# The first filter as native fp32 products on two 64-row tiles of TensorE's array

## The chip, the core and the metric

The kernel runs on one core of a Trainium2 chip. Its time is the device time of one execution in microseconds; that of the kernel before is the median of three runs.

## What is computed

64 graphs (B) of 128 nodes (N) each go through one message-passing layer with continuous filters; everything is fp32.

```
h = relu(layernorm(x))
g[b,i,j,:]  = exp(coeff * (adj[b,i,j] - offsets)^2)        # 64 offsets
hf[b,i,j,:] = ssp(W1 g + b1)         # first filter, 64 -> 128;  ssp(v) = softplus(v) - ln 2
Wf[b,i,j,:] = (W2 hf + b2) * adj * adj                     # second filter, 128 -> 128
y[b,i,:]    = sum over j of (Wa h)[b,j,:] * Wf[b,i,j,:]
out = x + Wd2 ssp(Wd1 y + bd1) + bd2
```

The two filters run over every pair (i, j), 1,048,576 of them, and are nearly all of the work.

## The kernel before

A tile is 8 rows i of one graph, so 1024 pairs; a graph has 16 tiles (TILES), and 1024 tiles run in all, in a loop over graphs (b) with the 16 steps (n) written out; t = 16 b + n. The order on each engine is the order of the code, and semaphores tie the engines together.

**Data.** Distances come by DMA, repeated on 64 partitions, so that each partition has one of the 64 offsets. The lower 64 partitions hold 512 of a tile's pairs (half u = 0), the upper 64 the other 512 (u = 1). ScalarE computes the square (L506) and the exponential (L512) of two tiles at a time into gauss, which has four buffers of 512 columns: 64 rows for one half, 64 for the other.

**First filter before (filter1, L589).** The product is 64 rows deep. The kernel fills the other 64 with a second part of the same number: fp32r is a shorter format, whose products leave one record each in the profile. VectorE writes the high part (split_high, L400, one cast of 64 x 512 for each half) and the low part of half 0 (split_low, L406, gauss minus high), GpSimd the low part of half 1 (L270). High and low stand in parts[:, buf, u, :] on one set of 64 partitions each. The weights w1_sb are stacked twice over the 128 partitions and split in the same way (w1_high, w1_low; the profile calls them w_high and w_low). Four products of 128 rows and 512 columns make a tile: w1_high with start for u = 0 and 1, then w1_low added, into z_ps[:, buf, half u].

**The rest of a tile.** ScalarE takes exp of z (L518) and ln (L555) into h. TensorE's filter2 (L601) makes 8 native fp32 products of 128 x 128 into filt_ps, with h as weights and w2_sb moving. VectorE multiplies by rf (messages, L420) into msg. TensorE's add_up (L621) sums over j with columns of a diagonal matrix as weights: 1 to 32 columns, on four column tiles of 32, 8 products a tile. At n = 1 start_sum (L612) opens the sum with a product whose weights, diag, are read with a stride of 33.

**TensorE's order in step n:** slot(b, n), one small product at n = 2, 4, 10, 12 and 14; filter2(t); filter1(t + 2), for the tile two steps ahead; at n = 1 start_sum; at odd n add_up for two tiles. The small products (L628 to L642) and rf (L336) belong to the rest of the layer. Ahead of the loop stand two filter1, the product L666 for a bound on z, and the first rf.

ScalarE does in step n: ln of tile t, at odd n the square for two tiles, exp of tile t + 1, at even n the gaussians for tiles t + 4 and t + 5.

Of the kernel before, what the change touches and what calls it, by code (L numbers as in the profile page):

```python
# [38 lines left out]
HALF = GROUPS * N  # L39
QUARTERS = 4  # L40
QT = TILES // QUARTERS
PAIRS = TILES // 2
CUTOFF = 5.0

# [24 lines left out]

def gnn_kernel(nc, x_t, adj_t, distances, weights, out_t):  # L70
    fp32 = mybir.dt.float32
    bf16 = mybir.dt.bfloat16
    fp32r = mybir.dt.float32r
    ALU = mybir.AluOpType
    ACT = mybir.ActivationFunctionType
    AX = mybir.AxisListType.X
# [2 lines left out]
    with ctx:  # L79
# [23 lines left out]
        wd1_sb, wd2_sb = columns_of("wd1_t"), columns_of("wd2_t")  # L103
        b2_all, bd2_all = columns_of("b2"), columns_of("bd2")
        w1_abs = sb("w1_abs", [P, M])
        w1_high = sb("w1_high", [P, F], fp32r)
        w1_low = sb("w1_low", [P, F], fp32r)
        b1_shift = sb("b1_shift", [P, 1])
        power_col = sb("power_col", [P, 1])
        z_bound = sb("z_bound", [P, 2])  # L110
# [22 lines left out]
        dist_wide = sb("dist_wide", [P, QUARTERS, QT, HALF])  # L133
        sq = sb("sq", [P, 2, 2, HALF])
        gauss = sb("gauss", [P, 4, HALF])
        parts = sb("parts", [P, 2, 2, HALF], fp32r)
        soft = sb("soft", [P, 2, 2 * HALF])
        h = sb("h", [P, 2, 2 * HALF])
        msg = sb("msg", [P, 4, 2, HALF])
# [19 lines left out]
        wide_in = [sem(f"wide_in_{k}") for k in range(QUARTERS)]  # L159
        sq_done = sem("sq_done")  # L160
        gauss_done = sem("gauss_done")
        high_done = sem("high_done")
        low_done = [sem("low_0_done"), sem("low_1_done")]
        z_ready = sem("z_ready")
        exp_done = sem("exp_done")
        clamp_done = sem("clamp_done")
# [80 lines left out]
        @block.gpsimd  # L247
        def _(pool):
            def set_diag(b, q):

                r = ROWS // QUARTERS
                to = diag[:, :].rearrange("p (c r s) -> p c r s", c=GROUPS, r=ROWS)[:, :, q * r:(q + 1) * r, 0]
                a = adj_sb[:, b % 2, :].rearrange("p (c r) -> p c r", c=GROUPS)[:, :, q * r:(q + 1) * r]
                nc.gpsimd.tensor_tensor(to, a, a, ALU.mult).then_inc(diag_set, 1)  # L254

            def norm_help(b):

                nc.gpsimd.tensor_tensor(x_bd2[:, b % 4, :], x_sb[:, b % 2, :], bd2_all[:, :], ALU.add)

                pool.wait_ge(var_ready, b + 1)  # L260
                nc.gpsimd.tensor_tensor(rstd[:, :], var_eps[:, :], power_col[:, :], ALU.pow).then_inc(rstd_done, 1)  # L261

            def rf_by_b2(b, count):
                pool.wait_ge(slot_done, count)
                nc.gpsimd.tensor_tensor(rf_b2[:, :], rf[:, b % 2, :], b2_all[:, :], ALU.mult).then_inc(rf_b2_done, 1)  # L265

            def split_low(tile, n, buf):

                pool.wait_ge(high_done, 2 * tile + 2)
                nc.gpsimd.tensor_tensor(parts[0:M, buf, 1, :], gauss[M:2 * M, n % 4, :],  # L270
                                        parts[M:2 * M, buf, 1, :].bitcast(fp32), ALU.subtract).then_inc(low_done[1], 1)

            nc.gpsimd.memset(diag[:, :], 0.0).then_inc(diag_zeroed, 1)
            pool.wait_ge(batch_in, LOADS)
            pool.wait_ge(weights_in, WEIGHTS)
            pool.wait_ge(cleared, 3)
            norm_help(0)
            pool.wait_ge(diag_zeroed, 1)
            for q in range(QUARTERS):
                set_diag(0, q)  # L280
            pool.drain()
            for tile, buf in ((0, 0), (1, 1), (2, 0)):
                split_low(tile, tile, buf)
            pool.drain()
            rf_by_b2(0, FIRST_SLOTS)
            pool.drain()
            with pool.Fori(0, B) as b:
                for n in range(TILES):
                    split_low(TILES * b + n + 3, n + 3, (n + 1) % 2)
                    others = n in (STEP_LOADED, SLOT_RF + 1, *QUARTER_STEPS)  # L290
                    if others:
                        pool.drain()
                    if n == STEP_LOADED:

                        pool.wait_ge(batch_in, LOADS * (b + 2))
                        norm_help(b + 1)
                    if n == SLOT_RF + 1:
                        rf_by_b2(b + 1, slot_count(b, SLOT_RF))
                    if n in QUARTER_STEPS:
                        q = QUARTER_STEPS.index(n)  # L300

                        pool.wait_ge(summed, MSG_CREDIT + 2 * TILES * b + 2 * QT * (q + 1))
                        set_diag(b + 1, q)
                    if others:
                        pool.drain()

        @block.vector
        def _(dve):
# [82 lines left out]
                dve.wait_ge(exp_done, tile + 1)  # L391
                nc.vector.tensor_scalar(soft[:, buf, :], soft[:, buf, :], EXP_CEILING, None, ALU.min).then_inc(clamp_done, 1)

            def split_high(b, n):


                dve.wait_ge(gauss_done, PAIRS * b + n // 2 + 1)
                for u in range(2):
                    own_half = slice(u * M, (u + 1) * M)
                    nc.vector.tensor_copy(parts[own_half, n % 2, u, :], gauss[own_half, n % 4, :]).then_inc(high_done, 1)  # L400

            def split_low(tile, n):


                dve.wait_ge(high_done, 2 * tile + 1)
                nc.vector.tensor_tensor(parts[M:2 * M, n % 2, 0, :], gauss[0:M, n % 4, :],  # L406
                                        parts[0:M, n % 2, 0, :].bitcast(fp32), ALU.subtract).then_inc(low_done[0], 1)

            def messages(t, b, n):

                buf = n % 4
                slot(b, n)

                dve.wait_ge(z_ready, t + 2)
                split_high(b, n + 3)
                for u in range(2):

                    dve.wait_ge(filt_ready, 2 * t + u + 1)
                    dve.wait_ge(summed, 2 * t + u + 1)
                    nc.vector.tensor_tensor(msg[:, buf, u, :].rearrange("p (c f) -> p c f", c=GROUPS),  # L420
                                            filt_ps[:, u, :].rearrange("p (c f) -> p c f", c=GROUPS),
                                            rf[:, b % 2, None, :].broadcast_to([P, GROUPS, F]),
                                            ALU.mult).then_inc(msg_done, 1)
# [15 lines left out]
            norm_stats(0)  # L439
            dve.wait_ge(weights_in, WEIGHTS)  # L440

            own(nc.vector.tensor_copy(w1_high[:, :], w1_sb[:, :]))
            own(nc.vector.tensor_tensor(w1_low[:, :], w1_sb[:, :], w1_high[:, :].bitcast(fp32), ALU.subtract))

            own(nc.vector.scalar_tensor_tensor(out=w1_abs[:, :], in0=w1_nat[:, :], scalar=-1.0, in1=w1_nat[:, :],
                                               op0=ALU.mult, op1=ALU.max))
            own(nc.vector.scalar_tensor_tensor(out=z_bound[:, 1:2], in0=b1_col[:, :], scalar=-1.0, in1=b1_col[:, :],
# [4 lines left out]
            dve.wait_ge(bound_row, 1)  # L452
            own(nc.vector.tensor_reduce(z_most[:, :], bound_ps, AX, ALU.max))
            nc.vector.tensor_scalar(z_safe[:, :], z_most[:, :], SAFE_Z, None, ALU.is_le).then_inc(flag_set, 1)
            split_high(0, 0)
            split_low(0, 0)
            normalise(0)
            split_high(0, 1)
            split_low(1, 1)
            take_x(first_ps, 1)  # L460
            take_rf(0, first_ps, 2)

            dve.wait_ge(z_ready, 1)
            split_high(0, 2)
            split_low(2, 2)
            dve.wait_ge(flag_set, 1)
            safe = dve.value_load(z_safe[0:1, 0:1], min_val=0, max_val=1)
            with dve.If(safe > 0):
                with dve.Fori(0, B) as b:
                    for n in range(TILES):  # L470
                        t = b * TILES + n
                        messages(t, b, n)
                        split_low(t + 3, n + 3)
                        between(b, n)
                    take_sum(b)
            with dve.Else():
                clamp(0, 0)
                with dve.Fori(0, B) as b:
                    for n in range(TILES):
                        t = b * TILES + n  # L480
                        buf = n % 2

                        dve.wait_ge(ln_done, t + 1)
                        nc.vector.scalar_tensor_tensor(out=h[:, buf, :], in0=z_ps[:, buf, :], scalar=b1_shift[:, 0:1],
                                                       in1=soft[:, buf, :], op0=ALU.add, op1=ALU.max).then_inc(h_done, 1)
                        clamp(t + 1, 1 - buf)
                        messages(t, b, n)
                        split_low(t + 3, n + 3)
                        between(b, n)
                    take_sum(b)  # L490

# [87 lines left out]

        @block.tensor  # L580
        def _(pe):
            def filter1(tile, buf):

                for w, first in ((w1_high, True), (w1_low, False)):
                    for u in range(2):
                        if first:

                            pe.wait_ge(low_done[u], tile + 1)
                        last = nc.tensor.matmul(z_ps[:, buf, u * HALF:(u + 1) * HALF], w[:, :], parts[:, buf, u, :],  # L589
                                                start=first, stop=not first)  # L590
                last.then_inc(z_ready, 1)

            def filter2(t, buf):
# [72 lines left out]
            nc.tensor.matmul(bound_ps, z_bound[:, 0:1], ident[:, :], start=True, stop=True).then_inc(bound_row, 1)  # L666
            filter1(0, 0)
            transpose_x(0, first_ps)
            filter1(1, 1)

            pe.wait_ge(slot_done, 1)
            project(first_ps)
# [3 lines left out]
            with pe.Fori(0, B) as b:  # L676
                for n in range(TILES):
# [2 lines left out]
                    slot(b, n)  # L680
                    filter2(t, buf)

                    filter1(t + 2, buf)
                    if n == 1:
                        start_sum(b)
                    if n % 2 == 1:
# [39 lines left out]
```

## Time and profile before

| | us |
|---|---|
| median of 3 runs | 3498.27 |
| lowest, highest | 3497.09, 3498.33 |
| span of the profiled execution | 3495.5 |
| TensorE busy | 3472.2 |
| ScalarE busy | 3178.2 |
| VectorE busy | 3090.5 |
| GpSimd busy | 1539.8 |

PE is a TensorE product, PEld its weight load, DVE VectorE, ACT ScalarE, POOL GpSimd. A product may leave one record in the profile or two. Records overlap, since a product's tail runs beside the next one, so the price of a record is the distance from its start to the next start, not its length.

### The profile page before, as it was taken

The page shows a single profiled execution, that of the slowest core. Times are in us where ns is not written, and L with a number is a line of the kernel's source. Part 1 is how long each engine was busy: PE and PEld are TensorE (multiplying, and loading weights), DVE is VectorE, ACT ScalarE, POOL GpSimd, SP SyncE. Part 2 cuts the span into 40 slices and gives each one's busy share as a digit, 9 for nine tenths or more (in the row PEclk, how much of TensorE's full clock was granted, in tenths as well). Part 3 has the DMA queues.
Part 4 walks back from the last instruction along what each step waited for, and adds up shares of the span by engine and source line. Part 5 has one row for each costly group of instructions (what it writes and reads, how often), then busy time and mean ns, then how long its engine had stood idle before and what let it go on. Part 6 is the DMA issues. An engine that isn't in the chain of part 4 may idle for free.

```text
span 3495.5 us, 105411 instructions
## 1 busy us (share of the span) xinstructions
PE 3472.2 (99%) x37522; PEld 3050.4 (87%) x37522; DVE 3090.5 (88%) x5920; ACT 3178.2 (91%) x3209; POOL 1539.8 (44%) x1487
## 2 busy tenths in 40 slices
PE   8999999999999999999999999999999999999999
PEld 6888888888888888888888888888888888888887
DVE  7888888888888888888888888888888888888888
ACT  8999999999999999999999999999999999999998
POOL 4444444444444444444444444444444444444443
PEclk9999999999999999999999999999999999999999
DMA  5333333343333333333333333333333333333331
GB/s 132 76 75 89 87 76 76 78 91 82 75 81 83 87 76 75 89 85 77 76 77 91 83 75 79 83 89 76 75 89 84 79 76 76 89 86 75 77 84 42
DMA packets 69372, 283.99 MB, mean 81 GB/s; under 512 B 11376, under 2 KB 36208, under 8 KB 36336
## 3 DMA queue, kind: packets, MB, share of 16 engines
q1 hardware_dynamic: 69360, 283.85, 35.8%
q8 instruction: 5, 0.08, 0.0%
q14 instruction: 7, 0.06, 0.0%
HBM read 279.61 MB, written 4.19 MB: 81 GB/s over the span
## 4 chain that ended last, share of the span: by engine, by line
PE 99%; DVE 0%; DMA 0%; issue 0%; SPq 0%; POOL 0%; DVEq 0%; ACT 0%
PE filt_ps L601 53%; PE z_ps L589 27%; PE y_ps L621 15%; PE slot_ps L642 1%; PE slot_ps L631 1%; PE slot_ps L638 1%; PE y_ps L612 1%; PE slot_ps L628 0%; PE slot_ps L635 0%; DMA weights_sb<-weights 0%; DVE parts L400 0%; POOL parts L270 0%; DVE xn L327 0%; SPq L205 0%; DVE parts L406 0%
## 5 line engine op out<-in xcount | busy, mean ns | idle before, releaser
L270 POOL TENSOR_TENSOR parts<-gauss,parts 64x512 fp32r<-64x512 f32 x1027 | 1330.3, 1295 | 1724.3 <-DVE parts L400 1724.3
L601 PEld LDWEIGHTS filt_ps<-weights_sb,h 128*128 128x128 f32 x16384 | 1954.9, 192 | 85.6 <-issue 40.7
L601 PE MATMUL filt_ps<-weights_sb,h 128*128 128x128 f32 x16384 | 2014.4, 276 | 1.4 <-DVE rf L336 0.7
L518 ACT ACTIVATE soft<-z_ps,weights_sb 128x1024 f32<-128x1024 f32 x1025 | 1140.2, 1112 | 285.0 <-PE z_ps L589 268.8
L420 DVE TENSOR_TENSOR msg<-filt_ps,rf 128x512 f32<-128x512 f32 x2048 | 1342.8, 687 | 47.8 <-PE filt_ps L601 12.8
L555 ACT ACTIVATE h<-soft 128x1024 f32<-128x1024 f32 x1024 | 1077.5, 1052 | 12.2
L400 DVE CAST parts<-gauss 64x512 fp32r<-64x512 f32 x2054 | 864.0, 421 | 66.5 <-issue 18.1
L406 DVE TENSOR_TENSOR parts<-gauss,parts 64x512 fp32r<-64x512 f32 x1027 | 709.3, 691 | 32.1
L589 PE MATMUL z_ps<-parts,w_high 128*128 128x512 f32 x2052 | 731.1, 437 | 2.9 <-DVE parts L406 2.1
L589 PE MATMUL z_ps<-parts,w_low 128*128 128x512 f32 x2052 | 643.4, 395 | 0.0
L506 ACT ACTIVATE sq<-dist_wide,weights_sb 128x1024 f32<-128x1024 f32 x515 | 587.7, 1141 | 8.5 <-DMA weights_sb<-weights 8.0
L621 PEld LDWEIGHTS y_ps<-msg,diag 128*1 128x1 f32 (+7 forms) x16384 | 401.3, 96 | 173.3 <-issue 116.4
L621 PE MATMUL y_ps<-msg,diag 128*1 128x128 f32 (+7 forms) x16384 | 546.3, 274 | 0.0
L512 ACT ACTIVATE gauss<-sq 128x1024 f32<-128x1024 f32 x514 | 538.6, 1048 | 0.1
L589 PEld LDWEIGHTS z_ps<-parts,w_low 128*128 128x128 f32 x2052 | 385.5, 188 | 90.8
L589 PEld LDWEIGHTS z_ps<-parts,w_high 128*128 128x128 f32 x2052 | 312.2, 192 | 5.0 <-DVE parts L406 3.0
L254 POOL TENSOR_TENSOR diag<-adj_sb 128x32 f32 (+1 forms) x260 | 83.5, 322 | 129.1 <-PE y_ps L621 67.7
L361 DVE TENSOR_TENSOR out_sb<-slot_ps,x_bd 128x128 f32<-128x128 f32 x65 | 18.9, 291 | 57.8 <-PE slot_ps L642 57.8
L261 POOL TENSOR_TENSOR rstd<-var_eps,power_col 128x1 f32<-128x1 f32 x65 | 49.2, 758 | 33.8 <-DVE var_eps L322 33.8
L340 DVE COPY yt<-slot_ps 128x128 f32<-128x128 f32 x65 | 19.0, 292 | 50.4 <-PE slot_ps L628 47.5
L344 DVE TENSOR_SCALAR zd<-slot_ps,weights_sb 128x128 f32<-128x128 f32 x65 | 22.8, 350 | 45.4 <-PE slot_ps L631 45.4
L265 POOL TENSOR_TENSOR rf_b<-rf,weights_sb 128x128 f32<-128x128 f32 x65 | 43.2, 664 | 20.6 <-issue 20.6
(50 smaller groups left out, 513.3 us busy)
## 6 DMA issues: line engine op xcount, KB each, us to landing
dist_wide<-distances SPq DMA_DIRECT2D x516, 512.0 KB, 6.2
x_sb<-x_t SPq DMA_DIRECT2D x65, 64.0 KB, 1.8
adj_sb<-adj_t SPq DMA_DIRECT2D x65, 64.0 KB, 1.8
out_t<-out_sb SPq DMA_DIRECT2D x64, 64.0 KB, 1.6
weights_sb<-weights SPq DMA_DIRECT2D x1, 545.5 KB, 6.8
```

The lines of the kernel that those rows point to most:

```text
L254: nc.gpsimd.tensor_tensor(to, a, a, ALU.mult).then_inc(diag_set, 1)
L270: nc.gpsimd.tensor_tensor(parts[0:M, buf, 1, :], gauss[M:2 * M, n % 4, :], parts[M:2 * M, buf, 1, :].bitcast(fp32), ALU.subtract).then_inc ...
L400: nc.vector.tensor_copy(parts[own_half, n % 2, u, :], gauss[own_half, n % 4, :]).then_inc(high_done, 1)
L406: nc.vector.tensor_tensor(parts[M:2 * M, n % 2, 0, :], gauss[0:M, n % 4, :], parts[0:M, n % 2, 0, :].bitcast(fp32), ALU.subtract).then_inc ...
L420: nc.vector.tensor_tensor(msg[:, buf, u, :].rearrange("p (c f) -> p c f", c=GROUPS), filt_ps[:, u, :].rearrange("p (c f) -> p c f", c=GROUPS),
L506: nc.scalar.activation(sq[:, n // 2 % 2, :, :], dist_wide[:, k, n % QT:n % QT + 2, :], ACT.Square, bias=offs_col[:, 0:1]).then_inc(sq_done, 1)
L512: nc.scalar.activation(gauss[:, n % 4:n % 4 + 2, :], sq[:, n // 2 % 2, :, :], ACT.Exp, scale=COEFF).then_inc(gauss_done, 1)
L518: nc.scalar.activation(soft[:, buf, :], z_ps[:, buf, :], ACT.Exp, bias=b1_col[:, 0:1]).then_inc(exp_done, 1)
L555: nc.scalar.activation(h[:, buf, :], soft[:, buf, :], ACT.Ln, bias=0.5, scale=0.5).then_inc(h_done, 1)
L589: last = nc.tensor.matmul(z_ps[:, buf, u * HALF:(u + 1) * HALF], w[:, :], parts[:, buf, u, :], start=first, stop=not first)
L601: last = nc.tensor.matmul(filt_ps[:, u, c * F:(c + 1) * F], h[:, buf, k:k + N], w2_sb[:, :], start=True, stop=True)
L621: last = nc.tensor.matmul(y_ps[c * ROWS:c * ROWS + row + 1, 0:F], diag[:, columns:columns + row + 1], msg[:, n % 4, u, c * F:(c + 1) * F], ...
```

## The change

filter1 no longer works on split parts. It multiplies gauss itself, as native fp32, with w1_sb itself. For each half u it uses only the 64 partitions on which that half's gaussians stand, which puts the product on the lower or the upper 64 rows of the array, a tile of 64 x 128. Each half's 512 columns are cut in two (SPLIT = 2), and the four products alternate between the two tiles: lower, upper, lower, upper. Each is a sum of its own (start and stop), the two halves in different banks of z_ps.

Gone are parts, w1_high, w1_low, split_high and split_low on VectorE and GpSimd, the semaphores high_done and low_done, VectorE's wait for z_ready, and GpSimd's drains between splits and other work. filter1 now waits for gauss_done.

```diff
-            def filter1(tile, buf):
-
-                for w, first in ((w1_high, True), (w1_low, False)):
+            def filter1(b, n):
+
+                pe.wait_ge(gauss_done, PAIRS * b + n // 2 + 1)
+                for q in range(SPLIT):
                     for u in range(2):
-                        if first:
-
-                            pe.wait_ge(low_done[u], tile + 1)
-                        last = nc.tensor.matmul(z_ps[:, buf, u * HALF:(u + 1) * HALF], w[:, :], parts[:, buf, u, :],
-                                                start=first, stop=not first)
+                        rows = slice(u * M, (u + 1) * M)
+                        part = slice(q * (HALF // SPLIT), (q + 1) * (HALF // SPLIT))
+                        last = nc.tensor.matmul(z_ps[:, n % 2, u * HALF + part.start:u * HALF + part.stop],
+                                                w1_sb[rows, :], gauss[rows, n % 4, part], start=True, stop=True)
                 last.then_inc(z_ready, 1)
...
             def messages(t, b, n):
 
                 buf = n % 4
                 slot(b, n)
-
-                dve.wait_ge(z_ready, t + 2)
-                split_high(b, n + 3)
                 for u in range(2):
...
                         messages(t, b, n)
-                        split_low(t + 3, n + 3)
                         between(b, n)
...
             with pool.Fori(0, B) as b:
                 for n in range(TILES):
-                    split_low(TILES * b + n + 3, n + 3, (n + 1) % 2)
-                    others = n in (STEP_LOADED, SLOT_RF + 1, *QUARTER_STEPS)
-                    if others:
-                        pool.drain()
...
-                    filter1(t + 2, buf)
+                    filter1(b, n + 2)
```

TensorE's queue at n = 1 of the loop, before. A row is a product, its output and operands, the columns of its weights by its moving columns, and how many stand together; REGISTER_ALU and ISA rows handle counters and waits.

```order
L601 MATMUL filt_ps<-weights_sb,h 128x128 x4
L588 REGISTER_ALU
L589 MATMUL z_ps<-parts,w_high 128x512 x2
L589 MATMUL z_ps<-parts,w_low 128x512 x2
L608 REGISTER_ALU
L611 REGISTER_ALU
L612 MATMUL y_ps<-rf_b,diag 128x128
L617 REGISTER_ALU
L621 MATMUL y_ps<-msg,diag 1x128 x4
```

And after, with the lines of the changed kernel (L547 is filter2, L535 filter1, L558 start_sum, L567 add_up):

```order
L547 MATMUL filt_ps<-weights_sb,h 128x128 x4
L535 MATMUL z_ps<-gauss,weights_sb 128x256 x4
L554 REGISTER_ALU
L557 REGISTER_ALU
L558 MATMUL y_ps<-rf_b,diag 128x128
L563 REGISTER_ALU
L567 MATMUL y_ps<-msg,diag 1x128 x4
```

Where four products of 512 columns stood between filter2 and the sums, four of 256 columns stand now, at the same place. On VectorE, before, the messages of step 1 and what stands around them:

```order
L397 REGISTER_ALU
L400 CAST parts<-gauss 64x512 x2
L418 ISA
L420 TENSOR_TENSOR msg<-filt_ps,rf 128x512
L418 REGISTER_ALU
L420 TENSOR_TENSOR msg<-filt_ps,rf 128x512
L405 ISA
L406 TENSOR_TENSOR parts<-gauss,parts 64x512
```

And after (L379 are the messages, L316 belongs to the small product of step 2):

```order
L377 ISA
L379 TENSOR_TENSOR msg<-filt_ps,rf 128x512
L377 REGISTER_ALU
L379 TENSOR_TENSOR msg<-filt_ps,rf 128x512
L316 ISA
```

The casts and the subtraction into parts are gone, and nothing stands between the messages of one step and those of the next but the small work of the layer.

## Rows read from the trace of the kernel before

**Rows 1.** The page: busy time of each engine; TensorE's granted clock in 40 slices.
```profile
PE 3472.2 (99%) x37522; PEld 3050.4 (87%) x37522; DVE 3090.5 (88%) x5920; ACT 3178.2 (91%) x3209; POOL 1539.8 (44%) x1487
...
PEclk9999999999999999999999999999999999999999
```

**Rows 2.** The page: the chain that ended last, share of the span by engine, by line.
```profile
PE 99%; DVE 0%; DMA 0%; issue 0%; SPq 0%; POOL 0%; DVEq 0%; ACT 0%
PE filt_ps L601 53%; PE z_ps L589 27%; PE y_ps L621 15%; PE slot_ps L642 1%; PE slot_ps L631 1%; PE slot_ps L638 1%; PE y_ps L612 1%; PE slot_ps L628 0%; PE slot_ps L635 0%; DMA weights_sb<-weights 0%; DVE parts L400 0%; POOL parts L270 0%; DVE xn L327 0%; SPq L205 0%; DVE parts L406 0%
```

**Rows 3.** The page's groups: line engine op out<-in xcount | busy us, mean ns | idle before, releaser.
```profile
L270 POOL TENSOR_TENSOR parts<-gauss,parts 64x512 fp32r<-64x512 f32 x1027 | 1330.3, 1295 | 1724.3 <-DVE parts L400 1724.3
L601 PEld LDWEIGHTS filt_ps<-weights_sb,h 128*128 128x128 f32 x16384 | 1954.9, 192 | 85.6 <-issue 40.7
L601 PE MATMUL filt_ps<-weights_sb,h 128*128 128x128 f32 x16384 | 2014.4, 276 | 1.4 <-DVE rf L336 0.7
L518 ACT ACTIVATE soft<-z_ps,weights_sb 128x1024 f32<-128x1024 f32 x1025 | 1140.2, 1112 | 285.0 <-PE z_ps L589 268.8
...
L555 ACT ACTIVATE h<-soft 128x1024 f32<-128x1024 f32 x1024 | 1077.5, 1052 | 12.2
L400 DVE CAST parts<-gauss 64x512 fp32r<-64x512 f32 x2054 | 864.0, 421 | 66.5 <-issue 18.1
L406 DVE TENSOR_TENSOR parts<-gauss,parts 64x512 fp32r<-64x512 f32 x1027 | 709.3, 691 | 32.1
L589 PE MATMUL z_ps<-parts,w_high 128*128 128x512 f32 x2052 | 731.1, 437 | 2.9 <-DVE parts L406 2.1
...
L621 PE MATMUL y_ps<-msg,diag 128*1 128x128 f32 (+7 forms) x16384 | 546.3, 274 | 0.0
L512 ACT ACTIVATE gauss<-sq 128x1024 f32<-128x1024 f32 x514 | 538.6, 1048 | 0.1
```

**Rows 4.** The chain in order of time, around 2010 and 2025: start us, us, what.
```profile
2006.60 0.92 PE z_ps L589 x4
2007.52 1.78 PE filt_ps L601 x16
2009.31 0.94 PE z_ps L589 x4
2010.24 1.00 PE y_ps L621 x32
...
2024.96 1.98 PE filt_ps L601 x16
```

**Rows 5.** Timeline of TensorE's products in narrow windows: start us, us, line, product, count.
```profile
2023.56 0.40 PE L589 MATMUL z_ps<-parts,w_low 128*128 128x512 f32 x1
2023.88 0.32 PE L621 MATMUL y_ps<-msg,diag 128*29 128x128 f32 x4
...
2024.69 0.27 PE L621 MATMUL y_ps<-msg,diag 128*32 128x128 f32 x1
2024.89 0.38 PE L601 MATMUL filt_ps<-weights_sb,h 128*128 128x128 f32 x1
...
2025.11 0.50 PE L601 MATMUL filt_ps<-weights_sb,h 128*128 128x128 f32 x3
...
2026.67 0.28 PE L601 MATMUL filt_ps<-weights_sb,h 128*128 128x128 f32 x1
...
2027.70 0.27 PE L601 MATMUL filt_ps<-weights_sb,h 128*128 128x128 f32 x1
```

**Rows 6.** The groups by line: the weight loads of L612.
```profile
L612 PEld LDWEIGHTS y_ps<-rf_b,diag 128*128 128x128 f32 x128 | 35.0, 311 | 2.7
```

**Rows 7.** Timeline of the start, ScalarE and TensorE: start us, us, line, instruction.
```profile
14.87 1.15 ACT L506 ACTIVATE sq<-dist_wide,weights_sb 128x1024 f32<-128x1024 f32 x1 [0.50 <-DMA dist_wide<-distances]
...
20.72 2.05 PE L601 MATMUL filt_ps<-weights_sb,h 128*128 128x128 f32 x16 [0.69 <-DVE rf L336]
24.68 0.49 PE L601 MATMUL filt_ps<-weights_sb,h 128*128 128x128 f32 x2 [0.68 <-DVE msg L420]
```

More of the change, by code:

```diff
@@ L41 @@
 QT = TILES // QUARTERS
+SPLIT = 2
 PAIRS = TILES // 2
@@ L71, in gnn_kernel @@
     fp32 = mybir.dt.float32
-    bf16 = mybir.dt.bfloat16
-    fp32r = mybir.dt.float32r
     ALU = mybir.AluOpType
@@ L105, in gnn_kernel @@
         w1_abs = sb("w1_abs", [P, M])
-        w1_high = sb("w1_high", [P, F], fp32r)
-        w1_low = sb("w1_low", [P, F], fp32r)
         b1_shift = sb("b1_shift", [P, 1])
@@ L135, in gnn_kernel @@
         gauss = sb("gauss", [P, 4, HALF])
-        parts = sb("parts", [P, 2, 2, HALF], fp32r)
         soft = sb("soft", [P, 2, 2 * HALF])
@@ L161, in gnn_kernel @@
         gauss_done = sem("gauss_done")
-        high_done = sem("high_done")
-        low_done = [sem("low_0_done"), sem("low_1_done")]
         z_ready = sem("z_ready")
@@ L265, in rf_by_b2 @@
                 nc.gpsimd.tensor_tensor(rf_b2[:, :], rf[:, b % 2, :], b2_all[:, :], ALU.mult).then_inc(rf_b2_done, 1)
[L267 to L271, printed above, removed]
             nc.gpsimd.memset(diag[:, :], 0.0).then_inc(diag_zeroed, 1)
@@ L280, in _ @@
                 set_diag(0, q)
-            pool.drain()
-            for tile, buf in ((0, 0), (1, 1), (2, 0)):
-                split_low(tile, tile, buf)
-            pool.drain()
             rf_by_b2(0, FIRST_SLOTS)
-            pool.drain()
             with pool.Fori(0, B) as b:
                 for n in range(TILES):
-                    split_low(TILES * b + n + 3, n + 3, (n + 1) % 2)
-                    others = n in (STEP_LOADED, SLOT_RF + 1, *QUARTER_STEPS)
-                    if others:
-                        pool.drain()
                     if n == STEP_LOADED:
@@ L303, in _ @@
                         set_diag(b + 1, q)
-                    if others:
-                        pool.drain()
         @block.vector
@@ L392, in clamp @@
                 nc.vector.tensor_scalar(soft[:, buf, :], soft[:, buf, :], EXP_CEILING, None, ALU.min).then_inc(clamp_done, 1)
[L394 to L407, printed above, removed]
             def messages(t, b, n):
@@ L440, in _ @@
             dve.wait_ge(weights_in, WEIGHTS)
-            own(nc.vector.tensor_copy(w1_high[:, :], w1_sb[:, :]))
-            own(nc.vector.tensor_tensor(w1_low[:, :], w1_sb[:, :], w1_high[:, :].bitcast(fp32), ALU.subtract))
             own(nc.vector.scalar_tensor_tensor(out=w1_abs[:, :], in0=w1_nat[:, :], scalar=-1.0, in1=w1_nat[:, :],
@@ L454, in _ @@
             nc.vector.tensor_scalar(z_safe[:, :], z_most[:, :], SAFE_Z, None, ALU.is_le).then_inc(flag_set, 1)
-            split_high(0, 0)
-            split_low(0, 0)
             normalise(0)
-            split_high(0, 1)
-            split_low(1, 1)
             take_x(first_ps, 1)
             take_rf(0, first_ps, 2)
-            dve.wait_ge(z_ready, 1)
-            split_high(0, 2)
-            split_low(2, 2)
             dve.wait_ge(flag_set, 1)
@@ L487, in _ @@
                         messages(t, b, n)
-                        split_low(t + 3, n + 3)
                         between(b, n)
@@ L668, in _ @@
             transpose_x(0, first_ps)
-            filter1(1, 1)
+            filter1(0, 1)
             pe.wait_ge(slot_done, 1)
```

## Prediction

> **What bounds the kernel now.** I read the page's busy shares and slices first, then its chain of work that ended last, then the groups of instructions, and last the timeline of TensorE at the borders between its kinds of work. TensorE is busy for 99% of the span, in every slice, with its clock at full grant [rows 1], and it holds 99% of the chain [rows 2]: filter2 (L601) 53%, filter1 (L589) 27%, the sums into y_ps (L621) 15%. Nobody keeps it waiting: the products of filter1 had 2.9 us of idle ahead of them in the whole run, while ScalarE waited 285 us for z_ps [rows 3]. So time is what TensorE's own queue takes, and work removed from VectorE, GpSimd or ScalarE is worth nothing by itself in the steady part.
>
> The chain in order of time gives the prices of TensorE's work [rows 4]. Sixteen records of filter2 take 1.78 us, 0.111 us each. A native fp32 product leaves two records: 1024 tiles of 8 products are 8192, and the count is 16384 [rows 3]. So one record takes 128 columns in 0.111 us, which is two cycles a column at 2.4 GHz and 4 ns. Four products of filter1, with 512 columns each at one cycle a column, take 0.92 us, 0.23 us each. Eight products of L621 leave 16 records, and 32 records (two tiles' worth) take 1.00 us, where 32 x 0.111 one after the other would be 3.55: they stand on four column tiles, and their first four records start within 0.03 us [rows 5]. Each product's two records follow each other in the queue, and still four products go at once: a tile of the array that is busy doesn't hold up the queue for the other tiles.
>
> **What a change of tile shape costs.** In rows 5 the last record of L621 starts at 2024.69. The first record of filter2 is entered at 2024.89, but the second follows at 2025.11, and in this stream a record takes 0.11, so the first really began at 2025.00. That is 0.31 after the last L621 record, where a stream without a border has 0.11: **0.20 us for the border**. Half of it is a pause before anything of the new shape is issued (2024.89 against 2024.80), the other half is the load of 128 weight columns, which lies open because it can't be fetched ahead. Going in, from filter1 to L621, the pause alone shows: 2023.56 to 2023.88 is 0.32, less 0.23 for the product, 0.09.
>
> **The change, part by part.** *Off the other engines:* 2054 casts and 1027 subtractions of VectorE (864 + 709 us) and 1027 of GpSimd (1330 us) [rows 3]. TensorE in the steady part covers them all, so zero. The new wait of filter1, for gauss, stands on a tile that ScalarE wrote two steps earlier; VectorE waits for z_ready no more. If that cover is wrong, ScalarE is next: it is busy for 3178 us [rows 1], 6.2 us per pair of tiles, against the 6.83 us that TensorE's pair takes now (3495.5 over 512), and more afterwards.
>
> *The products themselves:* now 4 of 512 columns in one pass, 0.92 us. Then 4 native ones of 256 columns, each two records, so 8 records of twice filter2's columns: 2 x 0.111 = 0.221 us. They alternate between the upper and lower 64 rows. If the two run side by side, as the four column tiles do, each has 4 records: 0.885, and 0.007 for the second tile's later start: **0.89 us**. The other bound is filter1's present pace for the same number of array cycles, 4 x 0.23 = 0.92. I take 0.89, as filter2 is the native kind. That is -0.03 x 1024 = -31 us, or zero at the other bound. No row shows two row tiles at once; no overlap at all would be twice that, 1.77.
>
> *The borders:* filter1 now has the shape of filter2, 128 x 128. Then it has 64 x 128 and stands between others. On even steps (8 a batch) filter2, filter1, filter2: two new borders. On odd steps filter1 is followed by L621, where a border stands today as well, so one new border; on step 1 L612 comes behind filter1, in the full shape, and again two are new. In all 64 x (8 x 2 + 7 x 1 + 2) = 1600 new borders. The price is bounded by 0 (if rows can be split without a pause) and 0.20; I take **0.20**, for the only borders in the trace cost that and the new ones end in a load of 128 columns as well. 1600 x 0.20 = +320 us. L612's weights are read with a stride, their load lasts 311 ns against 192 [rows 3, 6]; lying open it adds 0.12 x 64 = +8 us. A check by one step: from the last filter2 record to the next filter2 an even step has 1.03 us now (2026.67 to 2027.70 in rows 5); then 0.11 + 0.20 + 0.89 + 0.20 = 1.40, which is the 2 x 0.20 - 0.03 of this sum.
>
> *Start:* the first filter2 starts at 20.72, held by rf, behind splits of VectorE and GpSimd; the second only at 24.68, held by a message that stood behind splits [rows 7]. Without them ScalarE decides. It is free at about 16.0 (a square from 14.87, 1.15 long, rows 7), then come exp 1.11, Ln 1.05 (first filter2 at 18.2), exp, gaussians 1.05 and Ln of the next tile, 3.2 more [rows 3], so the second starts at 21.4: **-3 us**.
>
> Sum: -31 + 320 + 8 - 3 = +294 us. The profiled execution's span is 3495.5 us, so the span becomes 3790; the median of the runs lies 2.8 above the span, so **3792 us**, slower by 8.4%.
>
> **The rivals.** *No border between row shapes.* If only a change of the column split empties the array, the 320 and the 8 go, and what is left is -31 and -3: 3464 us, faster by 1%. For it: both borders in the trace change the columns, and the new one keeps all 128. Against it: the pause comes at every border in the trace and in both directions. It decides at a price of (31 + 3 - 8) / 1600 = 0.016 us a border; above that the kernel is slower. The Trainium skill, TensorEngine Tiling (Array Packing), Key Properties, states that changing the mode, not just the tile, drains the engine and lists 64 x 128 as a mode of its own; by it this rival falls. The pauses of rows 5 agree with it for columns; no row shows it for rows.
>
> *Half a border.* Either the pause or the open load is spared, 0.10 us each: 3792 - 160 = 3632 us.
>
> *The two tiles overlap only in part.* If the queue stands still whenever the next record's tile is busy, the order (both records of the upper tile, both of the lower) gives five record times for eight: 1.11 instead of 0.89, +226: 4018 us. Against it: the column tiles have the same order of records and go four at once. *Not at all:* 0.885 x 1024 = 906 more, 4698 us. For it: both tiles write all 128 partitions of z_ps at once, which no present product does together with another; the column tiles write different ones.
>
> *Loads within a row tile not hidden.* Three more loads of 0.10 a tile would lie open, +307: 4099 us. Against it: filter2 hides a load of 128 columns under each record and keeps 0.111. The Trainium skill, TensorE: Matmul & The Clock Gate, Part 3, states that a weight load overlaps running matmuls only where their row groups differ, which would make this case the rule; filter2's pace in rows 4, with all records on the same rows, speaks against it, so it gets little.
>
> **Chances.** Full borders with side-by-side tiles 0.70; half a border 0.10; no border 0.08; a border of about 0.02 us, so no difference, 0.01; partial overlap 0.04; open loads 0.02; no overlap 0.05. The forecast alone spans 3760 to 3823: a filter1 of 0.92 adds 31, a border of 0.18 takes 32. The range of 8 in 10 takes in the half border: 3620 to 3830. A measurement of this kernel can tell about 0.2% from no change; faster by more 0.08, within 0.01, slower 0.91.
>
> **What would show it.** In the profile after: 8 records of filter1 a tile, the lower tile's starting within some 10 ns of the upper's, pairs about 0.22 us apart; 0.2 us open before the first and behind the last; filter2's stretch on the chain up from 1.78 to about 1.98 everywhere; filter1's share of the chain over 30%; ScalarE waiting for z_ps far longer than 285 us. Pairs 0.44 us apart would mean no overlap. A filter2 stretch of 1.78 behind filter1 would mean no border, and a span under 3500. I would be wrong too if the clock grant fell in the new pauses, which a mean under 0.99 would show.

## The result, and the profile after

| | median, us | runs |
|---|---|---|
| before | 3498.12 | 4 |
| after | 3752.53 (3751.16 to 3754.48) | 4 |

The ratio is 1.073, with a 95% interval of 1.071 to 1.074: the kernel became 254 us slower. Forecast were 3792 us, 294 more; 40 us of the loss didn't come. The range of 8 in 10, 3620 to 3830, holds the time; the span of the forecast alone, 3760 to 3823, begins 7 us above it.

TensorE stays the bound and stays at full clock, and the other engines are relieved as the diff says. The page of the kernel after, busy time, granted clock and chain (compare rows 1 and 2):

```profile
PE 3729.8 (99%) x41626; PEld 3101.2 (83%) x41626; DVE 1609.2 (43%) x2837; ACT 3200.9 (85%) x3209; POOL 161.9 (4%) x460
...
PEclk9999999999999999999999999999999999999999
...
PE 99%; DMA 0%; issue 0%; ACT 0%; SPq 0%; DVE 0%; ACTq 0%
PE filt_ps L547 52%; PE z_ps L535 29%; PE y_ps L567 14%; PE y_ps L558 1%; PE slot_ps L588 1%; PE slot_ps L577 1%; PE slot_ps L584 1%; PE slot_ps L574 0%; PE slot_ps L581 0%; DMA dist_wide<-distances 0%; SPq L199 0%; ACT soft L464 0%; ACT h L501 0%; SPq L193 0%; ACT sq L452 0%
```

VectorE fell from 88% to 43%, GpSimd from 44% to 4%, and it bought nothing that can be seen here: TensorE has 99% of the chain, as before. The groups of the page after:

```profile
L464 ACT ACTIVATE soft<-z_ps,weights_sb 128x1024 f32<-128x1024 f32 x1025 | 1142.2, 1114 | 516.1 <-PE z_ps L535 511.1
L535 PE MATMUL z_ps<-gauss,weights_sb 64*128 64x256 f32 x8208 | 1165.7, 403 | 0.6 <-ACT gauss L458 0.6
```

The first filter has 8208 records (8 in each of 1026 tiles), and it never waited for gauss: 0.6 us in all. ScalarE's wait for z_ps grew from 285 us [rows 3] to 516. Where the time went is in the chain of the kernel after, in order of time (compare rows 4):

```profile
2020.80 1.98 PE filt_ps L547 x16
2022.78 1.06 PE z_ps L535 x8
2023.85 0.99 PE y_ps L567 x32
2024.84 1.98 PE filt_ps L547 x16
2026.82 1.06 PE z_ps L535 x8
2027.89 1.98 PE filt_ps L547 x16
...
2031.93 0.26 PE slot_ps L581
2032.19 1.79 PE filt_ps L547 x16
```

Three things are to be seen. filter2 takes 1.98 us wherever something of another shape stands ahead of it, where before it took 1.78 behind filter1 and 1.98 only behind the sums. Behind a small product (L581), which has the full shape, it still takes 1.79. The stretch of the first filter went from 0.92 or 0.94 us to 1.06. The sums are as they were, 0.99. At step 1 the chain shows the strided load too. The product that opens the sum had 0.34 us before and has 0.65 after:

```profile
2030.59 0.34 PE y_ps L612 x2
```

```profile
2001.66 0.65 PE y_ps L558 x2
```

The inside of one first filter, from the timeline of TensorE's products in narrow windows of the kernel after:

```profile
2005.07 0.27 PE L547 MATMUL filt_ps<-weights_sb,h 128*128 128x128 f32 x1
2005.28 0.49 PE L535 MATMUL z_ps<-gauss,weights_sb 64*128 64x256 f32 x2
...
2005.60 0.38 PE L535 MATMUL z_ps<-gauss,weights_sb 64*128 64x256 f32 x2
...
2005.81 0.38 PE L535 MATMUL z_ps<-gauss,weights_sb 64*128 64x256 f32 x2
...
2006.04 0.38 PE L535 MATMUL z_ps<-gauss,weights_sb 64*128 64x256 f32 x1
2006.34 0.38 PE L547 MATMUL filt_ps<-weights_sb,h 128*128 128x128 f32 x1
...
2006.56 0.39 PE L547 MATMUL filt_ps<-weights_sb,h 128*128 128x128 f32 x2
```

Records start in pairs, one on each tile. The last filter2 record starts at 2005.07 and would be followed by the next at 2005.18; the first pair is entered at 2005.28, a pause of 0.10. The second pair comes 0.32 later instead of 0.22: the open load of 128 columns. Then the pairs are 0.22 apart (2005.60, 2005.81). The last record starts at 2006.04, needs 0.22, and filter2 is entered at 2006.34, 0.08 late. Its second record follows after 0.22 instead of 0.11, the open load again. So a first filter between two filter2 has a border on each side, and between them four pairs at 0.216 us.

The weight loads show why part of a border is an open load. Before, filter2's first load behind a first filter began at 2027.48, 0.22 us ahead of its product at 2027.70 [rows 5]. After, the first load of filter1 begins at 2005.28, together with its product:

```profile
2027.48 0.64 PEld L601 LDWEIGHTS filt_ps<-weights_sb,h 128*128 128x128 f32 x4
```

```profile
2005.28 0.73 PEld L535 LDWEIGHTS z_ps<-gauss,weights_sb 64*128 64x128 f32 x8
```

At the start, the first two filter2 begin at 17.95 and 21.00 us instead of 20.72 and 24.68 [rows 7], as the timeline of the kernel after shows:

```profile
17.95 2.05 PE L547 MATMUL filt_ps<-weights_sb,h 128*128 128x128 f32 x16 [0.80 <-ACT h L501]
...
21.00 1.27 PE L547 MATMUL filt_ps<-weights_sb,h 128*128 128x128 f32 x9
```

### The profile page after: what moved, and what is told of

Same layout as the page of the kernel before. It is cut to its first block, busy times and chain, and to the rows that moved or that the text cites. A ratio compares the mean times of both kernels' runs of the same rounds, so it can differ in the third digit from the quotient of the medians.

```text
span 3749.4 us, 106817 instructions
## 1 busy us (share of the span) xinstructions
PE 3729.8 (99%) x41626; PEld 3101.2 (83%) x41626; DVE 1609.2 (43%) x2837; ACT 3200.9 (85%) x3209; POOL 161.9 (4%) x460
## 4 chain that ended last, share of the span: by engine, by line
PE 99%; DMA 0%; issue 0%; ACT 0%; SPq 0%; DVE 0%; ACTq 0%
PE filt_ps L547 52%; PE z_ps L535 29%; PE y_ps L567 14%; PE y_ps L558 1%; PE slot_ps L588 1%; PE slot_ps L577 1%; PE slot_ps L584 1%; PE slot_ps L574 0%; PE slot_ps L581 0%; DMA dist_wide<-distances 0%; SPq L199 0%; ACT soft L464 0%; ACT h L501 0%; SPq L193 0%; ACT sq L452 0%
## 5 line engine op out<-in xcount | busy, mean ns | idle before, releaser
L547 PEld LDWEIGHTS filt_ps<-weights_sb,h 128*128 128x128 f32 x16384 | 1914.6, 192 | 210.4 <-DVE msg L379 169.6
L547 PE MATMUL filt_ps<-weights_sb,h 128*128 128x128 f32 x16384 | 2068.2, 279 | 0.8 <-ACT h L501 0.8
L379 DVE TENSOR_TENSOR msg<-filt_ps,rf 128x512 f32<-128x512 f32 x2048 | 1416.8, 692 | 1418.4 <-PE filt_ps L547 1417.3
L535 PE MATMUL z_ps<-gauss,weights_sb 64*128 64x256 f32 x8208 | 1165.7, 403 | 0.6 <-ACT gauss L458 0.6
L535 PEld LDWEIGHTS z_ps<-gauss,weights_sb 64*128 64x128 f32 x8208 | 707.2, 186 | 170.7 <-ACT gauss L458 1.1
L567 PE MATMUL y_ps<-msg,diag 128*1 128x128 f32 (+7 forms) x16384 | 546.4, 274 | 0.0
L567 PEld LDWEIGHTS y_ps<-msg,diag 128*1 128x1 f32 (+7 forms) x16384 | 401.4, 96 | 157.8 <-DVE msg L379 148.4
L313 DVE COPY rf<-slot_ps 128x128 f32 x64 | 18.7, 292 | 107.7 <-PE slot_ps L584 107.7
L309 DVE TENSOR_SCALAR xnt<-slot_ps 128x128 f32<-128x128 f32 x64 | 18.7, 292 | 104.3 <-PE slot_ps L581 104.3
L558 PEld LDWEIGHTS y_ps<-rf_b,diag 128*128 128x128 f32 x128 | 34.2, 315 | 21.2 <-issue 21.2
L558 PE MATMUL y_ps<-rf_b,diag 128*128 128x128 f32 x128 | 46.4, 444 | 0.0
L577 PE MATMUL slot_ps<-yt,weights_sb 128*128 128x128 f32 x130 | 31.9, 327 | 2.7 <-DVE yt L317 2.7
```

The source lines that it names most:

```text
L535: last = nc.tensor.matmul(z_ps[:, n % 2, u * HALF + part.start:u * HALF + part.stop], w1_sb[rows, :], gauss[rows, n % 4, part], start=True ...
L547: last = nc.tensor.matmul(filt_ps[:, u, c * F:(c + 1) * F], h[:, buf, k:k + N], w2_sb[:, :], start=True, stop=True)
L558: nc.tensor.matmul(y_ps[:, 0:F], diag[:, 0:N * DIAG_STEP:DIAG_STEP], rf_b2[:, :], start=True, stop=False)
L567: last = nc.tensor.matmul(y_ps[c * ROWS:c * ROWS + row + 1, 0:F], diag[:, columns:columns + row + 1], msg[:, n % 4, u, c * F:(c + 1) * F], ...
L577: nc.tensor.matmul(slot_ps[:, :], wd1_sb[:, :], yt[:, :], start=True, stop=True).then_inc(slot_ready, 1)
```

## The experiments

Each time is a median of 4 runs (10 for the first), beside the kernel before at 3498 to 3499 us on the same chip. The changed kernel itself was timed only for the result above, where its four runs lie 3.3 us apart. A difference of 6 or 7 us to its 3752.5 is therefore small, and is believed here only where the trace shows it too.

### The relief of the other engines alone

```diff
-                for q in range(SPLIT):
+                for w, first in ((w1_high, True), (w1_low, False)):
                     for u in range(2):
-                        rows = slice(u * M, (u + 1) * M)
-                        part = slice(q * (HALF // SPLIT), (q + 1) * (HALF // SPLIT))
-                        last = nc.tensor.matmul(z_ps[:, n % 2, u * HALF + part.start:u * HALF + part.stop],
-                                                w1_sb[rows, :], gauss[rows, n % 4, part], start=True, stop=True)
+                        last = nc.tensor.matmul(z_ps[:, n % 2, u * HALF:(u + 1) * HALF], w[:, :], parts[:, n % 2, u, :],
+                                                start=first, stop=not first)
```

This starts from the kernel after, so the splits are gone; parts is filled once.

> The first filter as before (four fp32r products of 128 rows and 512 columns), but on constant parts that are written once at the start: the casts and subtractions of VectorE and GpSimd are left out, so z is not the filter's. Theory (the relief of the two engines is worth nothing in the steady part, and about 6 us at the start): 3492 us, 3488 to 3496, with 0.227 us per product as before. Rival (the traffic of the splits slows TensorE's reads, which is why a 512-column product takes 0.227 and not the 0.216 that a record with the same array cycles takes in the changed kernel): 0.216 a product, 45 us less, about 3447 us.

3494.2 us, ratio to before 0.999 (0.998 to 1.000), so the relief is worth under 4 us in all. The chain of the steady part has the prices of before:

```profile
2012.62 1.78 PE filt_ps L552 x16
2014.40 0.93 PE z_ps L540 x4
2015.33 1.00 PE y_ps L572 x32
```

The rival falls: an fp32r product of 512 columns keeps its 0.23 us with the splits gone. Only 0.3 us of the gain is there at the third filter2, which begins at 28.79 instead of 29.08. Filling parts takes VectorE 4.2 us at the start, so this run doesn't show what the start gains in the changed kernel. The rest comes in evenly over the loop, under 3 ns a tile.

### No borders, and no second tile

```diff
-                                                w1_sb[rows, :], gauss[rows, n % 4, part], start=True, stop=True)
+                                                w1_half[:, u, :], gauss[:, n % 4, part], start=True, stop=True)
```

> The changed kernel with the native products in the full shape: weights with w1 in one half of the rows and zeros in the other, so four products of 128 rows and 256 columns, one after the other, and no change of shape. Theory (side-by-side tiles halve the stream, borders cost 0.195 each at 1600 places and 8 us at the strided load): from 3752 us add 4 x 0.216 x 1024 = +885 and take off 0.195 x 1600 + 8 = 320: about 4317 us, 4290 to 4335. Rival (the borders cost little, and the changed kernel is slower for another reason, such as the two tiles slowing each other): about 4600 us or more if nothing comes back, under 4200 if the tiles hinder each other.

4312.9 us, 560 more than the changed kernel. In its chain filter2 is back at 1.78, and the eight records cost 1.73, 0.216 each:

```profile
2012.91 1.73 PE z_ps L539 x8
2014.64 1.78 PE filt_ps L551 x16
```

Against the changed kernel's 0.87 for the same products the stream costs 0.86 x 1024 = 881 us more, so some 320 come back by the missing borders and the covered load.

### Two borders more on the kernel before

```diff
             def filter1(tile, buf):
 
+                nc.tensor.matmul(z_ps[:, buf, 0:P], w1_sb[0:64, :], ident[0:64, :], start=True, stop=True)
                 for w, first in ((w1_high, True), (w1_low, False)):
```

The control has 128 rows in place of 64.

> The kernel before with one more native product of 128 rows and 128 columns ahead of each first filter (its result is overwritten). It is the control for the next kernel. Theory: two records of 0.111 us in each of 1024 tiles, +227 us: about 3725 us, 3715 to 3735. Rival (something other than TensorE has room to hide it): under 3700.

3723.9 us, 226 more than before: 0.22 us a tile, all of it seen.

> The same extra product, but with 64 rows instead of 128, so it stands as a 64 x 128 tile between two kinds of full shape: two borders more in each of 1024 tiles, on an otherwise unchanged kernel. Theory (0.195 a border): +400 us over the control, about 4125 us, 4100 to 4140. Rival (only a change of the column split costs): the same as the control, 3725. Rival (half a border): about 3925.

4123.2 us, 399.3 more than the control. The same product on 64 rows instead of 128, and 2048 more borders: 0.195 us each. The chain of the control and then of this kernel, in which the extra product (L584) takes 0.42 instead of 0.22 and the first filter behind it 1.13 instead of 0.93:

```profile
2013.55 0.22 PE z_ps L584 x2
2013.77 0.93 PE z_ps L590 x4
```

```profile
2013.60 0.42 PE z_ps L584 x2
2014.01 1.13 PE z_ps L590 x4
```

This is the most direct proof of the border's price. No split of the columns changes here, only that of the rows, and the whole price is paid. The rival without a border between row shapes falls, and so does half a border.

### How the products are cut

```diff
-SPLIT = 2
+SPLIT = 1
```

> The changed kernel with each half's 512 columns in one product: 4 records of 512 columns a tile instead of 8 of 256. Theory (each record costs its array cycles plus some 2.5 ns, loads hidden): 0.866 instead of 0.871 us, -5 us: about 3747 us, 3742 to 3753. Rival (each record of the 64-row tiles leaves part of its weight load open): clearly less, by 0.05 or more a tile, under 3700. Rival (with both records of a tile queued, the other tile has to wait longer): up to +0.2 a tile, 3950.

3746.5 us, 6 less than after. In the trace a step's first filter with its borders became 5 ns shorter, so 5 us in 1024 tiles, as four records fewer should give.

With SPLIT = 4:

> The changed kernel with each half's columns in four products: 16 records of 128 columns a tile. Theory (fixed cost 2.5 ns a record, loads of 0.104 hidden under records of 0.107): 0.881 instead of 0.871 us, +10 us: about 3763 us, 3757 to 3770. Rival (records of 128 columns take filter2's 0.111): +25 us, 3777. Rival (loads of both tiles go one after the other): 16 x 0.104 instead of 0.87, +800 us.

3782.1 us, 30 more, not 10. The rival with filter2's pace, 25 more, comes nearest: 16 records take 1.09 us on the chain, where 8 took 1.06.

```profile
2012.97 1.09 PE z_ps L535 x16
2014.07 1.98 PE filt_ps L547 x16
```

So a record of 128 columns has 0.111 us here as in filter2, while one of 256 has 0.216, less than twice that. Both have a weight load of 128 columns; the records of L621 whose loads are 1 to 32 columns come 0.109 apart. The reading that fits is that filter2 goes at the pace of its loads. No run changed the load of a 128-column record alone, so it stays a reading. Whatever the cause, it is why doubling 0.111 gave too much.

### Do the tiles have queues of their own?

```diff
-                for q in range(SPLIT):
-                    for u in range(2):
+                for u in range(2):
+                    for q in range(SPLIT):
```

> The changed kernel with the same four products in the order lower, lower, upper, upper. Theory (a queue for each tile, that is filled ahead): the upper tile starts about 7 ns later than now, +7 us: about 3760 us, 3752 to 3768. Rival (TensorE looks only a few instructions ahead, so the upper tile waits for the lower one's first product): +0.2 to 0.4 us a tile, 3960 to 4190 us.

3759.4 us, 7 more: four records of the lower tile stand ahead of the first of the upper one, and it starts only 7 ns later (13 ns behind the lower tile in the trace, instead of 7). A busy tile doesn't hold up the other one. With both halves on the lower rows:

```diff
-                        rows = slice(u * M, (u + 1) * M)
+                        rows = slice(0, M)
```

> The changed kernel with both halves on the lower 64 rows (both read the gaussians of half 0, so the second half's z is wrong). Same borders, same records, no second tile. Theory (the two tiles run fully side by side): 4 x 0.216 - 0.007 = 0.857 more a tile, +878 us: about 4630 us, 4615 to 4645. Rival (they slow each other): less is lost by putting them in a row, under 4600.

4633.8 us, 881 more, 0.860 a tile, and the first filter's stretch on the chain goes from 1.06 to 1.92:

```profile
2010.78 1.92 PE z_ps L535 x8
```

That is what four records take one after the other (0.864), less the few ns by which the second tile starts late. The two row tiles run fully side by side; writing the same partitions of two banks at once costs nothing measurable.

### Fewer borders

On the changed kernel, one border fewer for each pair of tiles:

```diff
...
-                    filter1(b, n + 2)
...
+                    if n % 2 == 0:
+                        filter1(b, n + 2)
+
+                        pe.wait_ge(exp_done, t + 2)
+                        filter1(b, n + 3)
```

> The changed kernel with both first filters of a pair of tiles made together, after the even step's filter2 (TensorE waits there for the exponential of the tile before; h has four buffers instead of two). A pair has 4 borders instead of 5, and at step 1 L558 stands behind filter2 again, without a border and with its strided load hidden. Theory (the loss is the borders): 512 x 0.195 + 64 x (0.195 + 0.12) = 120 us less than 3752.5: about 3633 us, 3622 to 3645. Rival (ScalarE, which gets its z in bunches, then keeps TensorE waiting): under half of it comes back, over 3690.

3740.6 us: 12 come back, not 120. The rival's number was met, but not by its mechanism: filter2 never starts sooner than 1.6 us after the h that it needs. The chain shows the border gone (two first filters in 1.93 instead of 2 x 1.06) and a longer stretch of sums, 1.18 instead of 0.99:

```profile
1999.64 1.93 PE z_ps L535 x16
2001.57 1.98 PE filt_ps L547 x16
2003.55 0.77 PE y_ps L567 x24
2004.32 0.01 issue
2004.34 0.40 PE y_ps L567 x8
```

The last eight records start at 2004.34. VectorE's timeline says why:

```profile
2003.59 0.69 DVE L379 TENSOR_TENSOR msg<-filt_ps,rf 128x512 f32<-128x512 f32 x1 [0.20 <-PE filt_ps L547]
```

The message of the second half ends at 2004.28. With the first filter gone from between filter2 and the sums, nothing covers the messages, and the last sums wait for them. That is 0.2 us in every pair of tiles but the first of a graph, where L558 gives them the time: 448 x 0.2 = 90 us. Some 15 us more are lost in all at the starts of the graphs, where the first filter2 begins 0.23 us later than in the changed kernel; why is open. A border was traded for a wait of its size.

On the kernel before, half the visits to the column tiles:

```diff
-                    if n % 2 == 1:
-
-                        add_up(t - 1, n - 1)
-                        add_up(t, n)
+                    if n % 4 == 3:
+                        for back in (3, 2, 1, 0):
+                            add_up(t - back, n - back)
```

> The kernel before, with the sums of four tiles made together at every fourth step instead of two at every second (msg has 8 buffers instead of 4). It takes away 256 of the 512 visits to the column tiles, each with a way in (0.108 us open) and a way out (0.196). Theory (a border costs the same wherever it stands): -78 us, about 3420 us, 3410 to 3430. Rival (three steps of 2.7 us in a row are shorter than ScalarE's 3.1 us a tile, and z comes only two tiles ahead, so TensorE waits): half or less of it, 3460 or more.

3558.4 us, 59 more instead of 78 less. ScalarE can't follow three steps without sums, and the chain runs through it:

```profile
2024.62 0.95 PE z_ps L589 x4
...
2025.59 0.04 ACT soft L518
...
2026.61 0.18 ACT gauss L512
...
2027.55 1.06 ACT h L555
...
2028.73 1.38 PE filt_ps L601 x10
```

TensorE ends a first filter at 2025.57, and the filter2 of the same tile starts at 2028.73. In between ScalarE makes the exponential, the gaussians and the logarithm of that tile, one after the other, 3.2 us. TensorE has only one filter2 and one first filter to do meanwhile, 2.7 us, and then waits; the sums covered this before. TensorE's timeline has the wait:

```profile
2025.39 1.95 PE L601 MATMUL filt_ps<-weights_sb,h 128*128 128x128 f32 x16
...
2028.73 2.05 PE L601 MATMUL filt_ps<-weights_sb,h 128*128 128x128 f32 x16 [0.46 <-ACT h L555]
```

The same happens at four of the 16 steps of every graph (3, 7, 11 and 15). There filter2 starts 0.13 us after its h each time, and 0.17 to 0.62 us later than it would without a wait, and its first load lies open. Together that is some 135 of the 137 us between the forecast and the time.

> The same on the changed kernel. Theory: the way in costs 0.09 there and the way out 0.196, 256 x 0.285 = -73 us, about 3680 us, 3670 to 3690. Here a step without sums takes 3.05 us, so ScalarE (3.1 a tile) keeps up. Rival (ScalarE): less than half of it, over 3715.

3733.3 us: 19 less, not 73. Part of this is ScalarE again, as the chain shows:

```profile
2004.72 1.98 PE filt_ps L547 x16
2006.70 1.09 PE z_ps L535 x8
...
2009.77 1.05 ACT h L501
2010.83 0.12 issue
2010.95 2.05 PE filt_ps L547 x16
```

Its pace per tile had been compared with a step of 3.05 us. What counts is the way from z to that tile's filter2, which on even steps is exponential, gaussians and logarithm, 1.11 + 1.05 + 1.05 = 3.2 us, and here it took from 2007.79 to 2010.95. In this kernel TensorE waits for it only at steps 7 and 11 of a graph, 0.20 and 0.14 us: 64 x 0.34 = 22 us.

The larger part was never there to gain. Where a visit to the column tiles is left out, filter1 on its 64 rows stands next to filter2 or to a small product of full shape, and that is a border too: the filter2 at 2004.72 stands behind a first filter and has 1.98 us. Only behind step 1, where L558 with its full shape stands last, does the way out go as well. So the forecast of 256 x 0.285 counted a way out at 192 places where a border stays, 192 x 0.196 = 38 us. 73 - 38 - 22 leaves 13, near the 19 measured.

### The price of an fp32r product

```diff
-                        last = nc.tensor.matmul(z_ps[:, buf, u * HALF:(u + 1) * HALF], w[:, :], parts[:, buf, u, :],
-                                                start=first, stop=not first)
+                        for k in range(2):
+                            last = nc.tensor.matmul(z_ps[:, buf, u * HALF + k * 256:u * HALF + k * 256 + 256], w[:, :],
+                                                    parts[:, buf, u, k * 256:k * 256 + 256],
+                                                    start=first and k == 0, stop=not first and k == 1)
```

> The kernel before with each fp32r product of 512 columns cut into two of 256, on the same data. What makes 0.227 to 0.232 us of a product that has 0.213 us of array cycles? Rival A (a fixed cost of 14 to 18 ns for each fp32r product): eight of 0.121 to 0.125, +45 to +75 us, 3545 to 3575. Rival B (a cost for each column): no change, 3498. Rival C (the weight load decides at this size, 0.111 a product): 8 x 0.111 = 0.89 instead of 0.92, -30 us, 3468.

3515.1 us, 16 more, ratio 1.005 (1.003 to 1.006). None of the three numbers; rival B comes nearest. The eight take 0.94 us.

```profile
2017.15 0.94 PE z_ps L590 x8
```

0.118 each against 0.231: the difference, 0.113 for 256 columns, is a cost for each column of 0.44 ns. A native record has 0.216 us for 256 columns, 0.84 ns each, which is 0.42 for each of the two cycles that the prediction counts. About 4 ns more of an fp32r product are fixed (16 us for 4096 more products). Why an fp32r column costs 5% more than one such cycle stays open; it isn't the splits (first experiment) and not the size.

## Why the prediction was right, and what was off

**TensorE alone decides; relief elsewhere is worth nothing in the steady part.** Right: the first experiment gives under 4 us in all, under 3 ns a tile in the loop.

**Two row tiles run side by side.** Right: 881 us are lost when both halves stand on one tile, and both rivals, partial and no overlap, fall. The reason given for it, that a tile's records don't block the queue, is what the order tile by tile shows.

**Loads within a row tile hidden.** Right, and so is the doubt about the rule in the Trainium skill, TensorE: Matmul & The Clock Gate, Part 3. That a load overlaps products only in other row groups would leave 0.10 us open at every record. On one row tile alone (all products on the same 64 rows) the records still follow each other every 0.216 us, and only the first load is open. The measurement decides.

**A border of row shapes costs what one of column shapes does.** Right in mechanism, a little high in size. The direct price is 0.195; in the changed kernel the way in is 0.20 and the way out 0.19. A pair of tiles got 3 borders and grew by 0.464 us in the mean over the trace; with the 0.06 that the stream saves on each tile added twice, that is 0.58 for three, 0.195 a border. 1600 x 0.195 = 312 instead of 320: 8 us of the 40. That changing the shape drains the engine, as the Trainium skill, TensorEngine Tiling (Array Packing), Key Properties, states, holds for rows here by the pause of 0.08 to 0.10 on either side; the open load is as much again.

**The stream.** This term was mis-sized, and it is the larger part of the 40. After, 0.89 us was forecast from twice filter2's record, and 0.87 was measured (4 x 0.216 + 0.007): a doubled record was taken to cost double, but the 0.111 holds something that doesn't grow with the columns. Before, 0.92 was taken, though rows 4 have 0.92 on even steps and 0.94 on odd ones, 0.93 in the mean. So the stream gained 0.06 and not 0.03 a tile, 61 us and not 31: 30 us of the 40.

**The strided load.** 8 us forecast. At step 1 filter1's border and the load come to 0.31 us more than the steps need otherwise, 0.19 + 0.12: as forecast.

**The start.** 3 us forecast, 3.7 measured at the second filter2 (21.00 instead of 24.68), which came 0.4 us earlier than worked out, and about 4 in all: the spans differ by 253.9, and 448 pairs at 0.464 with 64 first pairs of a graph at 0.78 would make 258. That is 1 us of the 40.

**The signs.** Two of those named came out lower. filter1 has 29% of the chain and not over 30, and filter2's stretch is 1.98 behind a first filter and behind the sums but 1.79 behind the small products, not 1.98 everywhere. Neither touches the sum, as no border was counted there.

So the change swaps a stream of 0.93 for one of 0.87, a gain of 61 us, gains 4 at the start, and pays about 312 + 8 us at its borders: 255, where 254 were measured.

## What to carry to other kernels

Put products of different tile shapes next to their like: each change of shape, of rows as of columns, cost 0.19 to 0.20 us here where a load of 128 columns came first in the new shape, half of it a pause and half that load lying open. Into the column tiles, with a load of 29 columns, it was 0.09, the pause. So a saving of 0.06 us in a block of products is eaten three times over by one border. Before borders are taken out by moving work together, look at what the moved work covered, and at which shapes then stand side by side: three such moves gave back 12 and 19 us of 120 and 73, or lost 59. And take the price of a record from one whose size you will use, since part of it may be the load's pace and not the columns'.

## What was not expected of the hardware

- Four records queued for one row tile, in place of two, delay the other tile by only 7 ns more (order tile by tile, +7 us in 1024 tiles).
- Native fp32 records of 128 columns with a 128-column load cost 0.111 us on both kinds of tile, those of 256 columns 0.216, and those of 512 no more than two of 256 (6 us less in all).
- An fp32r product costs 0.44 ns a column and some 4 ns. One of 512 columns took 0.23 us, where a native record of 256 columns, twice 0.42 ns a column, took 0.216.
